# A two-layer decoder: every engine's list of work in a new order, and the lent value rows sent by ScalarE

**Profile.** The page is one execution under the profiler, slowest core; times in us unless marked ns, Lnnn a source line. Parts: engine busy times, 40 slices in busy tenths (PEclk is TensorE's granted clock), DMA queues, the critical chain, the costliest instruction groups (busy, mean ns, idle before and its releaser), DMA issues.

```text
span 744.9 us, 20628 instructions
## 1 busy us (share of the span) xinstructions
PE 656.5 (88%) x7802; PEld 506.4 (68%) x7818; DVE 560.9 (75%) x2024; ACT 419.7 (56%) x1407; POOL 206.6 (28%) x213
## 2 busy tenths in 40 slices
PE   5777999999999899998878978899889999998886
PEld 3346677767777777777767956666666666666664
DVE  1335788988988999987656547888888888888853
ACT  3756777777777767773211224565555555556542
POOL 5411333333333315324344132222222222211100
PEclk9967999999999999999989998999999999999999
DMA  9774455545555535503412110000001111100000
GB/s 350 279 261 157 171 181 178 178 143 180 187 168 169 190 108 192 183 18 127 157 63 71 33 47 9 10 11 13 13 13 16 13 15 14 16 6 6 6 5 7
DMA packets 48722, 73.82 MB, mean 99 GB/s; under 512 B 2912, under 2 KB 43360, under 8 KB 45937
## 3 DMA queue, kind: packets, MB, share of 16 engines
q1 hardware_dynamic: 45585, 63.44, 24.6%
q0 software_dynamic: 2320, 5.18, 3.3%
q10 hardware_dynamic: 720, 3.88, 1.3%
HBM read 32.45 MB, written 38.47 MB: 95 GB/s over the span
## 4 chain that ended last, share of the span: by engine, by line
PE 53%; DVE 25%; issue 7%; ACT 6%; DMA 4%; another core or an unknown queue 2%; POOL 1%; SPq 0%; DVEq 0%; ACTq 0%
PE bank L566 43%; DVE k L1698 5%; PE bank L632 4%; PE bank L719 3%; DVE sc L1317 2%; ACT kbd L1233 1%; DMA rel_dram<-rext 1%; DVE nmxb L1386 1%; DVE kbd L1790 1%; DVE k L1676 1%; DVE early L1395 1%; ACT sc L1085 1%; DVE k L1682 1%; DMA xT_ld<-xT 1%
## 5 line engine op out<-in xcount | busy, mean ns | idle before, releaser
L1085 ACT ACTIVATE sc<-sc,nmxa 128x128 f32<-128x128 f32 x256 | 98.8, 393 | 6.5 <-DVE nmxa L1317 6.5
L505 POOL TENSOR_TENSOR early<-early,recb 128x616 f32<-128x616 f32 x32 | 38.9, 1218 | 173.1 <-DVE recb L1410 173.1
L1317 DVE CUSTOM_DVE_ANT_0 sc<-bank,rel 128x128 f32<-128x128 f32 x256 | 55.4, 287 | 15.9 <-PE bank L566 10.0
L566 PE MATMUL bank<-k,xdT 128*128 128x512 f32 x96 | 43.8, 592 | 9.6 <-ACT xdT L1119 9.6
L1085 ACT ACTIVATION_READ_ACCUMULATOR sc<-sc,nmxa 128x1 f32 x256 | 49.4, 193 | 0.0
L541 POOL TENSOR_TENSOR oTb<-x_all,row_sb 128x128 f32<-128x128 f32 x16 | 7.3, 456 | 141.1 <-DVE pTa L1719 141.1
L482 POOL TENSOR_TENSOR rext<-rext,ones 128x1008 f32<-128x1008 f32 x16 | 29.9, 1868 | 58.7 <-ACT rext L1063 58.6
L1063 ACT ACTIVATE rext<-bank 128x512 f32<-128x512 f32 x64 | 34.8, 607 | 18.9 <-PE bank L566 18.9
L1129 ACT ACTIVATE pTb<-bank 77x512 f32<-77x512 f32 x64 | 34.2, 588 | 19.7 <-PE bank L566 19.7
L1698 DVE TENSOR_TENSOR k<-bank,k_sb 128x512 f32<-128x512 f32 x64 | 41.0, 683 | 4.0 <-PE bank L566 3.9
L632 PE MATMUL bank<-k_sb,sc 128*128 128x128 f32 x256 | 37.2, 294 | 5.7 <-issue 3.8
(11 more groups left out here) (279 smaller groups left out, 1821.3 us busy)
## 6 DMA issues: line engine op xcount, KB each, us to landing
rel_dram<-rext SPq DMA_DIRECT2D x16, 2040.0 KB, 7.7
rel<-rel_dram SPq DMA_DIRECT2D x16, 960.0 KB
rext<-w_up SPq DMA_DIRECT2D x1, 1792.0 KB
rel<-w_down SPq DMA_DIRECT2D x1, 1792.0 KB
wb<-w_b ACTq DMA_DIRECT2D x1, 1604.0 KB, 16.5
xT_ld<-xT SPq DMA_DIRECT2D x16, 64.0 KB, 7.8
x_all<-x ACTq DMA_DIRECT2D x1, 1024.0 KB, 11.7
rel<-rel_dram SPq DMA_DIRECT2D x16, 64.0 KB
```

What stands on the lines that cost most here:

```text
L505: G.tensor_tensor(pB[:, part, :], pB[:, part, :], recb[:, part].unsqueeze(2).broadcast_to([P, 8, C]), ALU.mult).then_inc(b_even, 1)
L566: return pe.matmul(out_, lhsT, rhs, start=start, stop=stop)
L1085: last = A.activation(sc[:, h, :], sc[:, h, :], ACT.Exp, bias=nmxa[:, h:h + 1], scale=-1.0, accum_out=suma[:, h:h + 1])
L1317: last = V.tensor_tensor_reduce(out=sc[:, h, :], in0=bank[i][:, a * P:(a + 1) * P], in1=rel[:, t % 2, h, :], scale=-1.0, scalar=FAR, op0=A ...
```

**Starting point.**

- median of 3 runs: 745.85 us (744.15 to 747.56)
- profiled execution: 746.7 us, span 744.9 us
- TensorE busy: 656.5 us, 88%
- VectorE busy: 560.9 us, 75%
- ScalarE busy: 419.7 us, 56%
- GpSimd busy: 206.6 us, 28%
- mean granted TensorE clock: 0.966 of full

**Task.**

```python
# x: (16, 128, 128), ctx: (16, 77, 128); _layernorm has no scale or bias
x = _layernorm(x + _L0_attn_ref(x, ...))     # "a": 16 heads of 8, relative positions: Q.K/sqrt(8) + Q.rel_table[idx]
x = _layernorm(x + _L0_xattn_ref(x, ctx, ...))   # "b": 16 heads of 64 over 77 context rows
x = _layernorm(x + _L0_ffn_ref(x, ...))      # "r", "c": router, top 2 of 8, capacity 256 each, 7 experts 128-512-128
x = _layernorm(x + _L1_attn_ref(x, ...))     # "d": rope, rank-16 keys and queries, decay, gates, own layer norm
x = _layernorm(x + _L1_xattn_ref(x, ctx, ctx, ...))  # "e": 16 heads of 8 over the context
x = _layernorm(x + _L1_ffn_ref(x, ...))      # "f": ternary weights, quantised input, width-3 convolution, silu

# inside the router:
weights_flat = softmax(x @ router_w.T + router_b)
topk_vals, topk_idx = top_k(weights_flat, 2)
# each expert takes the first `cap` tokens that picked it, in the order of the tokens
```

**Patch.** The lists of all engines are written anew. Many differ from before only by where the round is cut (an entry at the head with shift s is the same as one at the end with shift s+1). What is moved within a round in the first stage: on TensorE `b_out` goes behind `b_r` and `keys`, `b_x` ahead of `b_lg`, `b_t0` ahead of `a_t1`; on VectorE `b_u1` and `a_qkv` go ahead of `b_sum0`, `b_norm` comes earlier; on ScalarE `a_e2` goes ahead of `b_e0` and `a_e3` behind `b_e3`. At the end of the stage `b_lg:14` stands ahead of `b_out:15`. In the second stage `d_x` and `f_turn` trade places on TensorE, `d_add` and `f_q1` and `d_r0` and `d_r1` on VectorE, and `f_x` and `f_ln` on ScalarE. Two groups of filler matmuls go, those of `b_lg` for slot 14 and of the rank of the batch (13, 14). The DMA of the lent rows is issued by ScalarE.

```diff
 ORDER1 = {
-    "pe": ("b_t2:-1 b_t3:-1 a_s:2 b_q b_s0 a_v:1 b_s1 keys:2 a_qkv:4 b_v0:-1 b_v1:-1 a_out:1 b_out:-1 b_r:-2 "
-            "rel_last:4 v0 rel:4 b_lg:-2 b_x:1 a_t0:2 a_t1:2 r_rank:-3 b_t0 a_t2:2 a_t3:2 b_t1").split(),
-    "dve": ("a_t3 b_t1:-2 b_t3:-2 a_m0:1 a_m1:1 b_qhi:-1 b_m0:-1 b_m1:-1 b_l0:-1 b_l1:-1 b_m2:-1 b_m3:-1 r_w:-20 "
-            "b_l2:-1 a_div b_l3:-1 b_u0:-2 b_norm:-3 b_u1:-2 a_qkv:3 b_sum0:-1 a_add r_p0:-4 b_rec0:-1 a_st "
-            "rel_last:3 a_ag b_sum1:-1 a_ln r_p1:-4 r_b:-4 b_rec1:-1 b_lg:-3 b_add:-2 r_a:-3 b_st:-2 b_ag:-2 a_rec:1 "
-            "r_n:-5 v0:-1 r_s:-3 a_t1:1 r_rows:-4 r_c:-4").split(),
-    "act": ("b_qlo:2 a_e0:4 a_e1:4 b_e0:2 b_e1:2 a_v:3 a_qkv:6 a_e2:4 a_e3:4 keys:4 b_e2:2 b_e3:2 b_r a_ln:3 v0:2 "
-            "rel0:6 rel1:6 b_x:3 rel2:6 r_a rel3:6 a_t0:4 b_ln:1 a_t2:4 b_t0:2 b_t2:2").split(),
+    "pe": ("b_s0 a_v:1 b_s1 a_qkv:4 b_v0:-1 b_v1:-1 a_out:1 b_r:-2 keys:2 b_out:-1 rel_last:4 v0 rel:4 b_x:1 b_lg:-2 "
+            "a_t0:2 b_t0 a_t1:2 r_rank:-3 a_t2:2 a_t3:2 b_t1 b_t2 b_t3 a_s:3 b_q:1").split(),
+    "dve": ("r_w:-21 b_t1:-2 b_t3:-2 a_m0:1 a_m1:1 b_qhi:-1 b_m0:-1 b_m1:-1 b_l0:-1 b_l1:-1 b_m2:-1 b_m3:-1 b_l2:-1 "
+            "a_div b_l3:-1 b_u0:-2 b_u1:-2 a_qkv:3 a_add r_p0:-4 a_st r_p1:-4 a_ag rel_last:3 b_sum0:-1 r_n:-5 "
+            "b_rec0:-1 a_ln b_sum1:-1 a_rec:1 r_b:-4 b_add:-2 b_rec1:-1 b_lg:-3 b_st:-2 b_ag:-2 r_a:-3 v0:-1 a_t1:1 "
+            "r_rows:-4 r_c:-4 a_t3:1 r_s:-3 b_norm:-2").split(),
+    "act": ("a_v:3 b_e0:2 a_qkv:6 b_e1:2 b_e2:2 b_e3:2 a_e3:4 b_r keys:4 a_ln:3 v0:2 rel0:6 b_x:3 rel1:6 rel2:6 "
+            "rel3:6 b_ln:1 r_a a_t0:4 a_t2:4 b_t0:2 b_t2:2 lend:2 b_qlo:3 a_e0:5 a_e1:5 a_e2:5").split(),
     "pool": "b_n0:1 b_n1:1 r_send:-9 rel_fill:5".split(),
-    "sp": "store_rel:6 load_rel:6 lend:3".split(),
+    "sp": "load_rel:6 store_rel:7".split(),
 }
 
 TAIL1 = {
...
-            "b_v1:14 b_out:14 b_r:13 b_t0:15 b_lg:13 b_t1:15 b_t2:15 b_t3:15 r_rank:12 b_v0:15 b_v1:15 b_r:14 "
-            "b_out:15 b_lg:14 b_r:15 b_lg:15 r_rank:14 r_rank:15").split(),
+            "b_t0:14 b_t1:14 b_t2:14 b_t3:14 b_q:15 v0:15 b_s0:15 b_s1:15 b_v0:14 b_v1:14 b_out:14 b_r:13 b_t0:15 "
+            "b_lg:13 b_t1:15 b_t2:15 b_t3:15 r_rank:12 b_v0:15 b_v1:15 b_r:14 b_lg:14 b_out:15 b_r:15 b_lg:15 "
+            "r_rank:14 r_rank:15").split(),
...
-            "r_n:9 b_lg:13 b_t1:15 b_t3:15 r_rows:12 r_c:12 b_norm:14 b_u0:15 r_w:12 b_u1:15 b_lg:14 b_add:15 r_n:12 "
-            "v0:15 r_a:14 b_st:15 b_ag:15 b_norm:15 r_s:14 r_p0:14 b_lg:15 r_p1:14 r_a:15 r_s:15 r_b:14 r_p0:15 "
-            "r_p1:15 r_b:15 r_rows:14 r_c:14 r_a:11 r_n:14 r_c:10 r_w:14 r_rows:15 r_c:15 r_w:15 r_w:11 r_w:6 r_b:11").split(),
+            "b_lg:13 b_norm:14 b_t1:15 b_t3:15 r_w:6 r_s:11 r_rows:12 r_c:12 r_w:12 b_u0:15 b_u1:15 r_c:10 b_lg:14 "
+            "r_a:14 r_n:12 b_add:15 b_st:15 b_ag:15 r_s:14 b_norm:15 v0:15 r_p0:14 b_lg:15 r_a:15 r_w:11 r_p1:14 "
+            "r_s:15 r_b:14 r_p0:15 r_p1:15 r_b:15 r_rows:14 r_c:14 r_n:14 r_w:14 r_rows:15 r_c:15 r_b:11 r_w:15").split(),
...
 ORDER2 = {
-    "pe": ("f_turn:-2 d_x:1 v1 e_out:-1 d_qk:1 e_x d_gv:1 e_q f_down:-2 d_rank:1 e_s f_x:-1 f_up:-1 e_nm d_s01:1 "
-            "e_st d_s3:1 e_inj d_v:1 d_out:1 e_v").split(),
+    "pe": ("v1 e_out:-1 d_qk:1 e_x d_gv:1 e_q f_down:-2 d_rank:1 e_s f_x:-1 f_up:-1 e_nm d_s01:1 e_st d_s3:1 e_inj "
+            "d_v:1 d_out:1 e_v d_x:2 f_turn:-1").split(),
...
-    "pool": "d_fade:1 gather:4 d_res:2 e_res:1".split(),
-    "sp": "f_store:-2".split(),
+    "pool": "e_res:3 d_res:4 gather:7 d_fade:5".split(),
+    "sp": "f_store:-1".split(),
 }
@@ SyncE
-            def lend(t):
-                if t == 0 or not makes_values(t):
-                    return
-                sp.wait_ge(v_lo, makers(t + 1))
-                sp.wait_ge(v_hi, makers(t + 1))
-                lo, hi = (0, LENT) if t % 3 == 1 else (LENT, C)
-                if t % 3 == 1:
-                    need(sp, values["b"], 2 * t)
-                sp.dma_start(v0s[lo:hi, :, :].rearrange("p h d -> p (h d)"),
-                             v0[C:C + hi - lo, :, :].rearrange("p h d -> p (h d)")).then_inc(ld_lent, 16)
@@ TensorE
             def b_lg(t):
-                if t == B - 2:
-                    idle(3, 3)
                 pe.wait_ge(xT_ready["b"], t + 1)
@@ TensorE, rank
-                if t >= B - 2:
+                if t == B - 1:
                     idle(3, 5)
@@ ScalarE
+            def lend(t):
+                if t == 0 or not makes_values(t):
+                    return
+                act.wait_ge(v_lo, makers(t + 1))
+                act.wait_ge(v_hi, makers(t + 1))
+                lo, hi = (0, LENT) if t % 3 == 1 else (LENT, C)
+                if t % 3 == 1:
+                    need(act, values["b"], 2 * t)
+                A.dma_start(v0s[lo:hi, :, :].rearrange("p h d -> p (h d)"),
+                             v0[C:C + hi - lo, :, :].rearrange("p h d -> p (h d)")).then_inc(ld_lent, 16)
```

More of the change, by code:

```diff
@@ L126 @@
 ORDER2 = {
-    "pe": ("f_turn:-2 d_x:1 v1 e_out:-1 d_qk:1 e_x d_gv:1 e_q f_down:-2 d_rank:1 e_s f_x:-1 f_up:-1 e_nm d_s01:1 "
-            "e_st d_s3:1 e_inj d_v:1 d_out:1 e_v").split(),
[3 rows of a table removed]
-            "e_m3:1 d_k:2 f_clamp d_m0:2 d_m1:2 d_m2:2").split(),
-    "act": ("e_e1 e_e2 d_v:1 e_e3 c_ln:2 d_ln:1 e_v d_x:2 d_ln2:1 f_turn:-1 e_x:1 e_ln d_gates:2 e_q:1 f_ln:-1 f_x "
+    "pe": ("v1 e_out:-1 d_qk:1 e_x d_gv:1 e_q f_down:-2 d_rank:1 e_s f_x:-1 f_up:-1 e_nm d_s01:1 e_st d_s3:1 e_inj "
+            "d_v:1 d_out:1 e_v d_x:2 f_turn:-1").split(),
[3 rows of a table added]
+            "e_m1:1 e_m2:1 e_m3:1 d_k:2 f_clamp").split(),
+    "act": ("e_e1 e_e2 d_v:1 e_e3 c_ln:2 d_ln:1 e_v d_x:2 d_ln2:1 f_turn:-1 e_x:1 e_ln d_gates:2 e_q:1 f_x f_ln:-1 "
             "d_sig:2 e_nm:1 f_exp f_sig e_e0:1").split(),
-    "pool": "d_fade:1 gather:4 d_res:2 e_res:1".split(),
-    "sp": "f_store:-2".split(),
+    "pool": "e_res:3 d_res:4 gather:7 d_fade:5".split(),
+    "sp": "f_store:-1".split(),
 }
@@ L418, in load_rel @@
                 sp.dma_start(rel[:, t % 2, H - 1, :], skewed[:, (H - 1) * M:(H - 1) * M + P]).then_inc(ld_rel[t % 2], 16)
-            def lend(t):
-                if t == 0 or not makes_values(t):
-                    return
-                sp.wait_ge(v_lo, makers(t + 1))
-                sp.wait_ge(v_hi, makers(t + 1))
-                lo, hi = (0, LENT) if t % 3 == 1 else (LENT, C)
-                if t % 3 == 1:
-                    need(sp, values["b"], 2 * t)
-                sp.dma_start(v0s[lo:hi, :, :].rearrange("p h d -> p (h d)"),
-                             v0[C:C + hi - lo, :, :].rearrange("p h d -> p (h d)")).then_inc(ld_lent, 16)
-            run(ORDER1["sp"], {"store_rel": store_rel, "load_rel": load_rel, "lend": lend}, BEGUN1, UNTIL1, TAIL1["sp"])
+            run(ORDER1["sp"], {"store_rel": store_rel, "load_rel": load_rel}, BEGUN1, UNTIL1, TAIL1["sp"])
             sp.wait_ge(st_rel, 16 * B)
@@ L1184, in _ @@
                 "b_t0": b_turn(0), "b_t2": b_turn(2), "b_ln": deviation("b"), "v0": v0_,
-                "b_r": copy_T(xT_ps["b"], 5, xTr[:], xT_ready["b"]), "r_a": route}, BEGUN1, UNTIL1, TAIL1["act"])
+                "b_r": copy_T(xT_ps["b"], 5, xTr[:], xT_ready["b"]), "r_a": route, "lend": lend}, BEGUN1, UNTIL1, TAIL1["act"])
             dlo = C_AT["a1_decay"][0]
```

**Outcome.** Run time went up by 0.9%.

| | before | after |
|---|---|---|
| median, 20 runs each | 746.31 us (740.76 to 753.19) | 753.83 us (746.25 to 757.17) |
| ratio to before | | 1.009, 95% interval 1.0062 to 1.0118 |
| profiled span | 744.9 us | 753.2 us |
| VectorE busy, 2024 instructions | 560.9 us | 576.7 us |

What follows compares the result with a forecast made beforehand. The prediction took TensorE to bound most of the first stage, VectorE close behind. It summed 745.85 - 1.4 (end of first stage) - 1 (moves) to 743.4 us, likeliest 743 us, range 735 to 750.

Steps and rivals of the forecast that it cites:

- The moves inside the rounds: First stage, all engines' lists: 1 us of gain counted, out of at most about 7 us over 270 us.
- the moves that the forecast named: First stage: output product behind the router's transpose, cross weights' first turn ahead of a self-attention turn, sums and exponentials later.
- the turn of the cross weights and the exponentials: Cross attention: sums and exponentials later, the turn needing them earlier; 0.5 us wait in each of 14 steps makes 751 us.
- the 2.4 us of gain that the forecast summed up: Whole kernel: 1.4 us from the end of the first stage and 1 us from the moves, taken off 745.85 us.
- TensorE bounds the first stage with VectorE close behind: 60 us from 180 us: TensorE computes for 58.45 us, VectorE 53.82, ScalarE 45.02 with room to spare.
- Ten issues of the lent rows on ScalarE: First stage: at most 0.82 us each, about 8 us where 15 us per 60 are free; nothing on the path.
- Slot 14's router product ahead of slot 15's output product: End of first stage: without six filler matmuls (1.46 us), slot 15's sum comes sooner; about 1.4 us off the end.
- Taking away the ten fillers: Ahead of rank 14: 4.61 us of fillers ran while TensorE waited for the picks anyway; removal frees nothing.
- The second stage's swaps: Second stage: two turns trading places stand back to back, 0.66 and 0.27 us, no wait between; counted zero.

**Why the prediction was wrong.**

The forecast was 743 us, a little faster than before; the change made the kernel 0.9% slower (753.83 us, ratio 1.009, 1.0062 to 1.0118).

**The main cause.** The change moves one VectorE instruction of each slot, the norm behind cross attention (`b_norm`, a TENSOR_SCALAR of 128x128 from one on-chip tile into another), from between two output copies to the end of VectorE's round before, some 10 us earlier. There GpSimd is filling the borders of the relative scores, two instructions of 1.9 us each a slot, and in ten of the sixteen slots the norm does not finish until one of them has: it takes up to 4.37 us in place of 0.34, 8.7 us more in all. Twice, at slots 8 and 10, that reaches TensorE as holes of 2.42 and 3.98 us. With that one entry put back the changed kernel took 742.37 us, ratio 0.9969 (0.9935 to 1.0004); with that one entry moved in the old kernel it took 751.51 us, ratio 1.0095 (1.0065 to 1.0125). With the entry left late but GpSimd's fills cut to one column, the changed kernel took 737.86 us, ratio 0.9924 (0.9897 to 0.9952), while the same cut gave the old kernel only 0.9969. So it is the meeting of the two engines that costs, and neither the place in the list nor what stands behind it in the queue by itself.

The Trainium skill, SBUF — State Buffer, section "Who interferes with whom", says that VectorE and GpSimd share one pair of ports, that whoever issues first holds it for the whole instruction while the other is blocked, and that a `tensor_scalar` can use that pair when its operands allow it. By that rule a held norm should end just behind a GpSimd instruction, and the trace agrees: it ended 0.09 us behind the second fill at 302.16 us, and 0.08 us behind the one at 252.82. On who goes first the trace differs: the norm of slot 10 began at 297.88 us, ahead of both fills (298.42 and 300.25), and both went before it. No run looks at the ports themselves; what the runs show is the holding and what ends it.

**The steps, one by one.**

- *The moves inside the rounds gain 1 us or open a wait of some 0.5 us a step, at worst 751 us.* This is the step that failed. The move of the norm was not among the moves that the forecast named, so its cost stood at nothing without a reason. The wait was looked for in the dependencies, at the turn of the cross weights and the exponentials. Those did no harm that shows: with the norm alone put back the kernel was at ratio 0.9969, near the 2.4 us of gain that the forecast summed up, though its interval (0.9935 to 1.0004) does not exclude nothing. The wait that came is in no dependency: the norm had its inputs, was issued, and stood still for GpSimd. Its price was also not alike in every step: in seven slots it was 0.2 us and in two 0.8 us, with little to show for it, and two slots, of 1.93 and 4.37 us, made the loss. The steps with the holes took 25.34 and 22.81 us in place of 21.54 and 18.39, 8.2 us more together; that the spans of the two traces differ by nearly the same, 8.3 us, is partly chance, as other gains and losses between them cancel.
- *TensorE bounds the first stage with VectorE close behind.* Right, and it is why the holes count in full. What was left out is the clock: in the 12 us around the first hole the granted clock fell to 0.73 of the upper level of 2.4 GHz, where before it was 1.00, so a part of the work went at the lower level of 1.2 GHz; sixteen query products took 3.57 us behind the second hole, and 2.02 us with the hole closed. A hole costs its own length and then some.
- *Ten issues of the lent rows on ScalarE, at most 0.82 us each, cost nothing.* Right, though 0.82 us was the median in the row of before and 0.85 the longest: they now take 0.83 us in the middle and one 1.3 us, and with the transfer back on SyncE the time stayed at 749.98 us, ratio 1.008 (1.0049 to 1.011).
- *Slot 14's router product ahead of slot 15's output product, without its fillers, gives 1.4 us.* The gap between the output product and the sum behind it did close from 1.53 to 0.3 us, 1.2 us of gain. A part went again, as the output product now starts behind the router product: from slot 14's turn to slot 15's sum it is 5.31 us in place of 5.73 (376.77 to 382.08, before 368.97 to 374.70), 0.4 us of net gain. Larger things lie around it: a little earlier, with the clock at its lower level, twelve other fillers took 5.05 us, and the wait before slot 15's router product was 4.58 us, before 3.25 us. That wait varies from trace to trace and is no work of the lists: with the norm put back and the rest as changed it was 0.37 us, with the transfer back on SyncE 3.90 us.
- *Taking away the ten fillers ahead of the router's ranking product for slots 13 and 14 frees nothing.* Nearly as forecast: the product still had to wait 2.55 us for the picks on VectorE. It now begins 0.06 us behind them, and with the fillers it began 0.33 us behind.
- *The second stage's swaps are worth zero.* Not quite: in the traces the new lists make ten steps 17.8 us in place of 17.6, some 2 us in all. It is the failed step once more, in small: in those rounds VectorE's clamp, a TENSOR_SCALAR of 128x512 within one on-chip tile, meets GpSimd's issue of a gather and takes 0.61 us in place of 0.43. With the old lists for this stage the clamp took 0.43 us in every round, and the time was 750.93 us, ratio 1.0103 (1.0069 to 1.0137), no better than with the new, so the 2 us do not show in the timed runs. Which entry of the lists makes the two meet was not tried.

**What to carry to other kernels.**

When an instruction of VectorE that goes from one SBUF tile to another is moved in a list, look at what GpSimd does at its new time, not only at its inputs and its users. In a profile, compare busy time at equal instruction counts: 15.8 us more for the same 2024 instructions said that something was being held, and the maximum beside the median of a tile (4369 ns beside 546, before 396 beside 339) said which. Busy time is a hint and not the price: 6.1 us of the 15.8 stayed when the norm was put back, in a kernel that was no slower than the old one. And where TensorE is the bound, price a hole with the slower clock behind it.

**What the runs showed of the hardware that was not expected.**

- A 128x128 fp32 TENSOR_SCALAR on VectorE that takes 0.34 us alone took 4.37 us beside GpSimd. It was issued during a send (297.44 to 298.41), ahead of both fills, and was passed over twice, at the end of the send and at the end of the first fill, before it got through behind the second; the one issued at 135.01 got in between the two fills and took 1.17 us. The same slots were hit in the same way in three traces of kernels with this order of the first stage (4.37 us three times at slot 10; 1.93 three times at slot 8).
- The issue of an indirect DMA by GpSimd holds it too: with the fills gone the norm at 291.31 ended at 291.86, with the send's end at 291.84.
- The issue of a gather does the same to a larger instruction: a 128x512 TENSOR_SCALAR that takes 0.43 us alone took 0.61 us and ended 0.22 us behind the gather's issue, in ten rounds of the kernel after and again in ten rounds of each kernel that kept the new lists of the second stage and was looked at (with the norm put back, with the transfer back on SyncE, with the small fills). In the first round of each, where it began 0.27 us ahead of the gather, it took 0.43 us.
- The new lists without the meeting are the quicker ones: with small fills 0.9924 against 0.9969 for the old order. The two intervals (0.9897 to 0.9952, 0.9941 to 0.9997) overlap a little, so this is likely and not certain.
